# A decoder on one core: rotary attentions that start their batches after the first chunk, and a linear attention that makes the next pair's values before this pair's mix

## The chip, the core and the metric

The kernel runs on one core of one Trainium2 chip, in one launch. The metric is device time in microseconds (us), taken as the median of several executions. Times in the rows are those of one profiled execution, counted from the start of its span.

## What is computed

The reference is a decoder of four layers on x of shape 32 x 56 x 128 (32 batches, 56 tokens, 128 features), each layer with a self-attention, a cross-attention to a context of 1500 tokens, and a feed-forward part. The change touches two of the self-attentions.

Layer 2, a linear attention with decay (16 heads of 32 features):

```python
def step(carry, qkv):
    S_K, C_QV, G = carry
    q_t, k_t, v_t = qkv
    C_prev = GAMMA * C_QV
    k_C = jnp.einsum('bhk,bhkv->bhv', k_t, C_prev)
    G = GAMMA * G + k_t[..., :, None] * k_C[..., None, :]
    S_K = GAMMA * S_K + k_t[..., :, None] * k_t[..., None, :]
    C_QV = C_prev + q_t[..., :, None] * v_t[..., None, :]
    S_C = jnp.einsum('bhij,bhjv->bhiv', S_K, C_QV)
    o_t = jnp.einsum('bhk,bhkv->bhv', q_t, S_C - G)
    return ((S_K, C_QV, G), o_t)
```

Layer 3, two rotary attentions one after the other (16 heads of 8 features), the first global with a latent for keys and values, the second local with a window of 32:

```python
q, k = (rope(q, BASE), rope(k, BASE))
q, k = (qk_norm(q), qk_norm(k))          # x * rsqrt(mean(x*x) + EPS), per head
...
scores = jnp.einsum('bhqd,bhkd->bhqk', q, k) / np.sqrt(HD)
scores = jnp.where(mask, scores, -1e+30)
out = jnp.einsum('bhqk,bhkd->bhqd', softmax(scores), v) @ wo
...
x = x + global_latent_attn(rmsnorm(x, norm1_w), ...)
x = x + local_gqa_attn(rmsnorm(x, norm2_w), ...)
```

## The kernel before

The kernel is a chain of stages. Each stage opens a block in which every engine has its own instruction list, written out by hand and tied together by semaphores; the block ends with a barrier of all engines. Tokens lie with the 128 features in the partitions and batches and tokens along the free axis. The 32 batches are four chunks of eight (`CH` = 4, `CB` = 8) for norms and projections, and 16 pairs in the linear attention.

**Linear attention** (`linear_attention_2`, L2105). The step-by-step recurrence is computed as matrix products over the 56 tokens. In the loop over n from -1 to 15 TensorE runs, in this order, `make_products(n + 1)` (L2180, 64 matmuls, 32 partitions each), `mix_masked(n)` (L2192), the `projection(n)` of queries or keys of a later group of four batches, if there is one (L2163), `mix_values(n)` (L2210), `make_values(n + 1)` (L2199), and after every fourth pair `project_out` (L2218). A float32 matmul shows as two records. Which other engine stands between two of them: VectorE masks the products twice into `lhs` and `rhs` (L2294) and copies the masked mixing, times the decay, into `mixing` (L2299, semaphore `mixing_kept`); ScalarE copies the projection out of PSUM (`keep_made`, L2254, `made_kept`), the mix (`keep_mixed`, L2263, `mixed_kept`) and the values (`keep_values`, L2259, `v_kept`). PSUM is tight: projection and mix share banks 6 and 7 (`MADE`), so the mix waits for `made_kept`; masked mixing and values share bank 4, so `make_values` waits for `mixing_kept`. In `projection(n)` there is work for n = -1 to 12.

**Rotary attention** (`rotary_attention`, L2332), called once with tag `g_` (global) and once with `l_` (local). Eight units (`UNITS` = 8: queries and keys of each of four chunks) are projected (L2397), rotated on VectorE (`rope`, L2549 to L2553), squared, and their roots are taken on ScalarE (L2479 to L2487). Then VectorE multiplies all eight by their inverse roots: `normalise_unit` (L2560 one operation for queries, L2563 two for keys). Only then does its loop over the batches begin. For each batch t TensorE makes the values (L2414) and the scores (L2424) of batch t, and the mix of batch t - 2 with its sums (L2439); VectorE scales the scores and adds the mask (`add_mask`, L2570); ScalarE takes exponentials (L2502); GpSimd spreads the queries of a batch over the heads ahead of the scores (L2533). Every fourth batch VectorE takes a reciprocal (L2576) and scales the mix (L2578); every eighth, from t = 11 on, TensorE projects a chunk out (L2446) and VectorE adds it (L2584). The scores of batch b wait until the units of its own chunk are normalised (`3 * (b // CB) + 3` counts of `normed`), use PSUM bank b % 3, and wait for the mask of batch b - 3; `mix_values(b)` waits for the exponential of batch b.

Of the kernel before, what the change touches and what calls it, by code (L numbers as in the profile page):

```python
# [12 lines left out]
B = 32  # L13
# [2091 lines left out]
def linear_attention_2(chip):  # L2105
# [11 lines left out]
    with ExitStack() as own:  # L2117
# [38 lines left out]
        @block.tensor  # L2156
        def _(pe):
            def project(g, queries):
                wait(pe, "made_kept", number(g, queries))
                wait(pe, "mixed_kept", 2 * (g - 2) + 1 + (not queries))  # L2160
                whole = wq if queries else wk
                for j in range(HJ):
                    mm = nc.tensor.matmul(ps[:, MADE + j // 2, GC * (j % 2):GC * (j % 2) + GC], whole[:, P * j:P * j + P], xn[:, GB * g:GB * g + GB, 0:S],  # L2163
                                          start=True, stop=True)
                mm.then_inc(s["made"], 1)

            def make_products(n):
                g = n // 2
                pe.wait_ge(s["made_kept"], 2 * g + 2)
                if n == 0:  # L2170
                    pe.wait_ge(s["cleared"], 1)
                wait(pe, "lhs_done", n)
                wait(pe, "rhs_done", n)
                for j in range(HJ):
                    for b in range(2):
                        cols = slice(S * (2 * (n % 2) + b), S * (2 * (n % 2) + b) + S)
                        for head in range(HG):
                            r = slice(DH * head, DH * head + DH)
                            for twice in range(2):
                                mm = nc.tensor.matmul(ps[64 * twice:64 * twice + S, head, S * (HJ * b + j):S * (HJ * b + j) + S], k[g % 2][r, j, cols],  # L2180
                                                      q[g % 2][r, j, cols], start=True, stop=True)
                mm.then_inc(s["products_done"], 1)

            def mix_masked(n):
                pe.wait_ge(s["rhs_done"], n + 1)
                pe.wait_ge(s["lhs_done"], n + 1)
                pe.wait_ge(s["v_kept"], n + 1)
                wait(pe, "added", (n - 1) // 4)
                for h in range(HX):
                    for b in range(2):  # L2190
                        at = HJ * b + h // HG
                        mm = nc.tensor.matmul(ps[64 * b:64 * b + S, MIXING + h // 8, S * (h % 8):S * (h % 8) + S], lhs[n % 2][:, h % HG, at, :],  # L2192
                                              rhs[n % 2][:, h % HG, at, :], start=True, stop=True)
                mm.then_inc(s["mixing_done"], 1)

            def make_values(n):
                wait(pe, "mixing_kept", n)
                for b in range(2):
                    mm = nc.tensor.matmul(ps[64 * b:64 * b + 64, VALUES, :], xn[:, 2 * n + b, :], wv[:], start=True, stop=True)  # L2199
                mm.then_inc(s["v_done"], 1)  # L2200

            def mix_values(n):
                pe.wait_ge(s["mixing_kept"], n + 1)
                last = projection(n)
                pe.wait_ge(s["made_kept"], number(*last) + 1 if last else 2 * GROUPS)
                for j in range(HJ):
                    for head in range(HG):
                        for b in range(2):
                            h, r = HG * j + head, slice(64 * b, 64 * b + S)
                            mm = nc.tensor.matmul(ps[DH * head:DH * head + DH, MADE + b, S * j:S * j + S], v[n % 2][r, DH * h:DH * h + DH],  # L2210
                                                  mixing[r, h // 8, h % 8, :], start=True, stop=True)
                mm.then_inc(s["mixed"], 1)

            def project_out(c):
                pe.wait_ge(s["mixed_kept"], 4 * c + 4)
                wait(pe, "mixing_kept", min(4 * c + 5, NP_))
                for j in range(HJ):
                    mm = nc.tensor.matmul(ps[:, OUT, 0:CT], wo[:, j, :], mixed[:, j, CB * c:CB * c + CB, :], start=(j == 0), stop=(j == HJ - 1))  # L2218
                mm.then_inc(s["projected"], 1)

            for c in range(CH):
                norm.centre(pe, c)
            for c in range(CH):
                norm.power(pe, c)
            pe.wait_ge(s["queries_landed"], 2 * 16)
            norm.wait_scaled(pe, 0)
            norm.wait_scaled(pe, 3)
            project(0, True)
            project(0, False)
            pe.wait_ge(s["values_landed"], 16)  # L2230
            for n in range(-1, NP_):
                if n + 1 < NP_:
                    make_products(n + 1)
                if n >= 0:
                    mix_masked(n)
                part = projection(n)
                if part:
                    project(*part)
                if n >= 0:
                    mix_values(n)  # L2240
                if n + 1 < NP_:
                    make_values(n + 1)
                if n > 0 and n % 4 == 0:
                    if n == 4:
                        pe.wait_ge(s["out_landed"], 16)
                    project_out(n // 4 - 1)
            project_out(CH - 1)

        @block.scalar
        def _(act):  # L2250
            def keep_made(g, queries):
                wait(act, "products_done", 2 * (g - 1))
                act.wait_ge(s["made"], number(g, queries) + 1)
                nc.scalar.copy((q if queries else k)[g % 2].rearrange("p (a h) c -> p a (h c)", h=2), ps[:, MADE:MADE + 2, 0:2 * GC]).then_inc(s["made_kept"], 1)  # L2254

            def keep_values(n):
                act.wait_ge(s["v_done"], n + 1)
                wait(act, "mixed", n - 1)
                nc.scalar.copy(v[n % 2][:], ps[:, VALUES, :]).then_inc(s["v_kept"], 1)  # L2259

            def keep_mixed(n):
                act.wait_ge(s["mixed"], n + 1)
                nc.scalar.copy(mixed[:, :, 2 * n:2 * n + 2, :].rearrange("p j b s -> p b j s"),  # L2263
                               ps[:, MADE:MADE + 2, 0:GC].rearrange("p b (j s) -> p b j s", s=S)).then_inc(s["mixed_kept"], 1)

            nc.scalar.preload_act_table_set("natural_log")
            for c in range(CH):
                norm.square(act, c)
            for c in range(CH):
                norm.log(act, c)  # L2270
            for c in range(CH):
                norm.inverse(act, c)
            keep_made(0, True)
            keep_made(0, False)
            for n in range(-1, NP_):
                part = projection(n)
                if part:
                    keep_made(*part)
                if n >= 0:
                    keep_mixed(n)  # L2280
                if n + 1 < NP_:
                    keep_values(n + 1)

        @block.gpsimd
        def _(pool):
# [4 lines left out]
        def _(dve):  # L2290
# [17 lines left out]
                norm.scale(dve, c)  # L2308
            for c in range(CH):
                norm.wait_scaled(dve, c)  # L2310
            nc.vector.memset(ps[:, 0:HG, :], 0.0)
            nc.vector.memset(ps[:, MIXING:MIXING + 2, :], 0.0).then_inc(s["cleared"], 1)
            dve.wait_ge(s["masks_landed"], 3 * 16)
            for n in range(-1, NP_):
                if n + 1 < NP_:
# [16 lines left out]
def rotary_attention(chip, tag, latent, last):  # L2332
# [10 lines left out]
    with ExitStack() as own:  # L2343
# [36 lines left out]
        def _(pe):  # L2380
# [37 lines left out]
            def scores(b):  # L2418
                pe.wait_ge(s["normed"], 3 * (b // CB) + 3)
                pe.wait_ge(s["diag_ready"], b + 1)  # L2420
                if b == 0:
                    pe.wait_ge(s["squared"], UNITS)
                wait(pe, "masked", b - 2)
                nc.tensor.matmul(ps[:, b % 3, 0:CT], k_parity[:, b].rearrange("p k s -> p (k s)"), diag[b % 3].rearrange("p j s -> p (j s)"),  # L2424
                                 start=True, stop=True).then_inc(s["scores_done"], 1)
# [119 lines left out]
        def _(dve):  # L2545
# [9 lines left out]
            def normalise_unit(n):  # L2555
                c, queries = unit(n)
                dve.wait_ge(s["root"], n + 1)
                wait(dve, "roped", n + 1)
                if queries:
                    nc.vector.tensor_tensor(qn[:, chunk[c], :], norm.by_batch(roped[n][:]), norm.by_batch(root[n][:]), ALU.mult).then_inc(s["normed"], 1)  # L2560
                else:
# [29 lines left out]
                norm.scale(dve, c)  # L2591
            for n in range(UNITS):
                rope(n)
            for n in range(UNITS):
                normalise_unit(n)
            for t in range(B + 2):
                if t < B:
                    add_mask(t)
                if t % QUAD == 1 and t > QUAD:
                    scale_mix((t - QUAD) // QUAD)  # L2600
                if t % CB == 4 and CB < t < B:
# [198 lines left out]
```

## Time and profile before

| | |
|---|---|
| median of 3 runs | 4232.51 us (4217.76 to 4238.39) |
| profiled execution, own time | 4240.81 us |
| span of the profiled execution | 4239.0 us |
| TensorE matmuls, share of the span | 3631.5 us, 86% |
| VectorE | 2559.1 us, 60% |
| ScalarE | 2099.3 us, 50% |
| GpSimd | 1553.1 us, 37% |
| instructions of TensorE's queue, fetched | 365 packets, 5.98 MB |
| linear attention | 1562 to 1755 us, matmuls 143.54 of 193 us, granted clock 0.91 |
| global rotary attention | 2793 to 2917 us, matmuls 106.61 of 124 us, granted clock 0.81 |
| local rotary attention | 2917 to 3029 us, matmuls 93.56 of 112 us, granted clock 0.90 |

The granted clock (PEclk) is TensorE's clock as a share of 2.4 GHz; 0.50 is 1.2 GHz. "issue" as a releaser means that the engine waited for nothing that the profile shows. PE is a matmul, PEld the weight load ahead of it, DVE is VectorE, ACT ScalarE, POOL GpSimd.

### The profile page before, as it was taken

Reading aid. Unit: us, or ns where it says so; the run is one execution under the profiler, and the core shown is the slowest. Engines: PE = TensorE matmul, PEld = TensorE weight load, DVE = VectorE, ACT = ScalarE, POOL = GpSimd, SP = SyncE. Lnnn points to the kernel's source line nnn. Section 1 sums busy time; section 2 is a strip of 40 time slices with the busy share of each in tenths; the row PEclk is TensorE's granted clock in tenths of the full one; section 3 lists DMA queues with packets and bytes.
Section 4 is the critical chain, followed back from the end, with each engine's and each line's share of the span. In section 5 each row is a group of like instructions: output and inputs, shape, how many; then the busy total and the mean of one; then the engine's idle time right before and its main releaser. Section 6 shows DMA issues by size and latency. Waiting matters only on the chain. (4 is left out here: it accounts for less than half of the span.)

```text
span 4239.0 us, 113125 instructions
## 1 busy us (share of the span) xinstructions
PE 3631.5 (86%) x48174; PEld 2493.0 (59%) x48174; DVE 2559.1 (60%) x4447; ACT 2099.3 (50%) x2832; POOL 1553.1 (37%) x1827
## 2 busy tenths in 40 slices
PE   7976459999997887799999988978899999983698
PEld 5654227777775445477777754434477777761475
DVE  4522568877774445578777753345578777756543
ACT  3344437766664232267666652344376666651010
POOL 1100037667661000267667620012476676620000
PEclk9998779999998899999999988988899999995798
DMA  4062045655651430356655621100356556520575
GB/s 147 2 252 104 2 108 148 151 145 147 156 140 37 97 85 4 93 140 151 154 141 149 156 50 55 54 7 8 85 138 155 149 140 159 150 57 1 141 194 130
DMA packets 203247, 464.39 MB, mean 110 GB/s; under 512 B 87486, under 2 KB 94398, under 8 KB 202590
## 3 DMA queue, kind: packets, MB, share of 16 engines
q1 hardware_dynamic: 200622, 455.30, 41.4%
q8 instruction: 365, 5.98, 0.6%
q10 hardware_dynamic: 2160, 2.29, 0.2%
q14 instruction: 100, 0.82, 0.1%
HBM read 212.72 MB, written 1.72 MB: 51 GB/s over the span
## 5 line engine op out<-in xcount | busy, mean ns | idle before, releaser
L1435 DVE TENSOR_REDUCE x_bank_top<-ps 112x1 f32<-112x500 f32 x2304 | 1419.2, 672 | 469.8 <-PE ps L1151 463.3
L1287 ACT ACTIVATE x_probs_t<-ps 128x1344 f32<-128x1344 f32 x768 | 991.8, 1291 | 211.3 <-PE ps L1168 206.8
L1168 PEld LDWEIGHTS ps<-x_queries,x_keys 128*128 128x128 bf16 x9216 | 488.1, 98 | 330.4 <-issue 150.3
L1151 PE MATMUL ps<-x_keys,x_queries 96*112 96x500 bf16 x2304 | 633.8, 381 | 24.7 <-DMA x_keys<-x_key_part 15.2
L1168 PE MATMUL ps<-x_queries,x_keys 128*128 128x112 bf16 x9216 | 584.2, 213 | 38.8 <-ACT x_probs_t L1287 36.6
L1181 PE MATMUL ps<-x_probs_t,x_values 128*32 128x112 f32 x18432 | 490.5, 263 | 5.5 <-ACT x_probs_t L1287 4.1
L1181 PEld LDWEIGHTS ps<-x_probs_t,x_values 128*32 128x32 f32 x18432 | 443.3, 111 | 70.2 <-issue 65.2
L1368 POOL TENSOR_TENSOR x_key_part<-x_key_whole,x_nothing 128x500 bf16<-128x500 f32 x270 | 337.2, 1249 | 255.9 <-ACT x_key_whole L1272 255.9
L1372 POOL TENSOR_TENSOR x_key_part<-x_key_left,x_nothing 128x500 bf16<-128x500 f32 x270 | 340.4, 1261 | 21.2
L1139 PE MATMUL ps<-x_wv,x_ctx_t 128*128 128x128 f32 (+1 forms) x2304 | 329.3, 286 | 10.4 <-issue 10.4
L1151 PEld LDWEIGHTS ps<-x_keys,x_queries 96*112 96x112 bf16 x2304 | 258.9, 131 | 128.0 <-DVE x_bank_top L1435 37.1
L1374 POOL TENSOR_TENSOR x_key_part<-x_key_left,x_key_part 128x500 bf16<-128x500 f32 x270 | 311.3, 1153 | 21.2
L1370 POOL TENSOR_TENSOR x_key_left<-x_key_whole,x_key_part 128x500 f32<-128x500 f32 x270 | 307.1, 1137 | 21.2
L1388 POOL MEMSET x_nothing<- 128x500 f32 x3 | 1.5, 515 | 812.7 <-issue 812.7
L1139 PEld LDWEIGHTS ps<-x_wv,x_ctx_t 128*128 128x128 f32 (+1 forms) x2304 | 281.3, 191 | 20.8 <-issue 13.8
L1125 PE MATMUL ps<-x_ctx_t,x_wk 128*128 128x500 f32 x540 | 272.4, 585 | 0.0
L1292 ACT COPY x_mixed<-ps 128x112 f32<-128x112 f32 x192 | 48.5, 253 | 377.0 <-PE ps L1181 376.0
L1272 ACT ACTIVATE x_key_whole<-ps,x_bk 128x500 f32<-128x500 f32 x270 | 182.9, 677 | 99.9 <-PE ps L1125 99.9
L1658 ACT ACTIVATE e_silu<-ps 128x448 f32<-128x448 f32 x192 | 104.5, 544 | 247.8 <-PE ps L1631 247.8
L1631 PE MATMUL ps<-xn_lead,e_w 128*128 128x448 f32 x512 | 223.9, 544 | 3.0 <-DMA e_share<-m_weight_rows 3.0
L1278 ACT COPY x_values<-ps 128x512 f32<-128x512 f32 x288 | 168.3, 585 | 56.3 <-PE ps L1139 56.2
L1637 PE MATMUL ps<-e_hidden,e_w 128*128 128x448 f32 x384 | 181.5, 554 | 9.1 <-DVE e_hidden L1676 5.0
(455 smaller groups left out, 4521.8 us busy)
## 6 DMA issues: line engine op xcount, KB each, us to landing
x_keys<-x_key_part SPq DMA_DIRECT2D x1143, 192.0 KB, 3.7
x_ctx_t<-in_ctx_t SPq DMA_DIRECT2D x96, 750.0 KB, 6.1
cm_ctx_n<-in_ctx_n SPq DMA_DIRECT2D x32, 768.0 KB, 6.0
cm_ctx_t<-in_ctx_t SPq DMA_DIRECT2D x32, 750.0 KB, 8.3
e_share<-m_weight_scratch SPq DMA_DIRECT2D x32, 490.0 KB
e_spread_out<-m_slot_scratch SPq DMA_DIRECT2D x32, 490.0 KB
x_queries<-x_query_part SPq DMA_DIRECT2D x558, 28.0 KB, 2.7
e_share<-m_weight_rows SPq DMA_DIRECT2D x32, 448.0 KB, 6.1
```

The source lines that it names most:

```text
L1125: nc.tensor.matmul(ps[:, TURNS, 0:KB], wk[:], ctx_t[i % CONTEXTS][:, KB * n:KB * n + KB], start=True, stop=True).then_inc(k_done, 1)
L1139: mm = nc.tensor.matmul(ps[0:ROWS[k], TURNS, P * c:P * c + P], ctx_t[i % CONTEXTS][:, CHUNK[k]], wv[:], start=True, stop=True)
L1151: nc.tensor.matmul(ps[0:RW, n, 0:KB], queries[i // 2 % 2][0:TALL, p, i % 2, :], keys[i % 2][0:TALL, p, KB * n:KB * n + KB], start=True, st ...
L1168: mm = nc.tensor.matmul(ps[:, TURNED + c // VC, RW * (c % VC):RW * (c % VC) + RW], keys[i % 2][:, p, KT * c:KT * c + KT], queries[i // 2 % ...
L1181: mm = nc.tensor.matmul(ps[32 * g:32 * g + 32, MIX, RW * h:RW * h + RW], values[i % 2][0:ROWS[c], c, (PF + 1) * p:(PF + 1) * p + 32], prob ...
L1287: nc.scalar.activation(probs_t[PROBS[p]].rearrange("k (n c) r -> k n (c r)", c=VC), ps[:, TURNED:TURNED + VR, 0:VC * RW], ACT.Exp, scale=s ...
L1368: nc.gpsimd.tensor_tensor(part[0][:, cols], key_whole[n][:], nothing[:], ALU.add).then_inc(k_high, 1)
L1370: nc.gpsimd.tensor_tensor(key_left[:], key_whole[n][:], part[0][:, cols], ALU.subtract).then_inc(k_rest, 1)
L1372: nc.gpsimd.tensor_tensor(part[1][:, cols], key_left[:], nothing[:], ALU.add).then_inc(k_mid, 1)
L1374: nc.gpsimd.tensor_tensor(part[2][:, cols], key_left[:], part[1][:, cols], ALU.subtract).then_inc(k_low, 1)
L1435: nc.vector.tensor_reduce(bank_top[0:RW, p, n:n + 1], ps[0:RW, n, 0:KB], AX_X, ALU.max).then_inc(topped, 1)
L1631: mm = nc.tensor.matmul(ps[:, 4 + 2 * (n % 2) + m, 0:CT], w[u][:, s, m, :], tokens[c], start=True, stop=True)
```

## The change

In the linear attention `make_values(n + 1)` on TensorE and `keep_values(n + 1)` on ScalarE move ahead of `mix_values(n)` and `keep_mixed(n)`, a wait for the mixed copy of the pair before is added, and two zero fills of PSUM swap places. In the rotary attentions only units 0 and 1 are normalised before the batches; units 2 to 7 are normalised behind the masks of batches 1, 3, 9, 11, 17 and 19. A wait of the first scores for all squares is dropped, and units 0 and 1 wait for all rotations.

```diff
             def mix_values(n):
                 pe.wait_ge(s["mixing_kept"], n + 1)
+                wait(pe, "mixed_kept", n)
                 last = projection(n)
...
                 part = projection(n)
                 if part:
                     project(*part)
+                if n + 1 < NP_:
+                    make_values(n + 1)
                 if n >= 0:
                     mix_values(n)
-                if n + 1 < NP_:
-                    make_values(n + 1)
...
                 part = projection(n)
                 if part:
                     keep_made(*part)
+                if n + 1 < NP_:
+                    keep_values(n + 1)
                 if n >= 0:
                     keep_mixed(n)
-                if n + 1 < NP_:
-                    keep_values(n + 1)
...
-            nc.vector.memset(ps[:, 0:HG, :], 0.0)
-            nc.vector.memset(ps[:, MIXING:MIXING + 2, :], 0.0).then_inc(s["cleared"], 1)
+            nc.vector.memset(ps[:, MIXING:MIXING + 2, :], 0.0)
+            nc.vector.memset(ps[:, 0:HG, :], 0.0).then_inc(s["cleared"], 1)
...
             def scores(b):
                 pe.wait_ge(s["normed"], 3 * (b // CB) + 3)
                 pe.wait_ge(s["diag_ready"], b + 1)
-                if b == 0:
-                    pe.wait_ge(s["squared"], UNITS)
                 wait(pe, "masked", b - 2)
...
             def normalise_unit(n):
                 c, queries = unit(n)
                 dve.wait_ge(s["root"], n + 1)
-                wait(dve, "roped", n + 1)
+                if n < 2:
+                    dve.wait_ge(s["roped"], UNITS)
...
             for n in range(UNITS):
                 rope(n)
-            for n in range(UNITS):
-                normalise_unit(n)
+            normalise_unit(0)
+            normalise_unit(1)
             for t in range(B + 2):
                 if t < B:
                     add_mask(t)
+                if t % CB in (1, 3) and t < B - CB:
+                    normalise_unit(2 * (t // CB + 1) + t % CB // 2)
                 if t % QUAD == 1 and t > QUAD:
                     scale_mix((t - QUAD) // QUAD)
```

## Rows read from the trace of the kernel before

**Rows 1.** Timeline, linear attention: start, duration, instruction, [idle before <-releaser]

```profile
1609.42 0.84 PE L2210 MATMUL ps<-la_mixing,la_v 56*32 56x56 f32 x64 [1.15 <-ACT la_q L2254]
...
1610.19 1.08 PE L2199 MATMUL ps<-la_wv,xn_lead 128*64 128x512 f32 x4
...
1613.17 0.76 PE L2180 MATMUL ps<-la_q,la_k 32*56 32x56 f32 x51 [0.94 <-issue]
...
1613.86 1.87 PE L2192 MATMUL ps<-la_rhs,la_lhs 128*56 128x56 f32 x64
...
1615.90 1.08 DVE L2299 TENSOR_TENSOR la_mixing<-ps,la_decay 128x896 f32<-128x896 f32 x1
...
1617.52 0.91 ACT L2254 COPY la_k<-ps 128x896 f32<-128x896 f32 x1 [5.62 <-PE ps L2163]
...
1618.57 0.96 PE L2210 MATMUL ps<-la_mixing,la_v 56*32 56x56 f32 x64 [1.14 <-ACT la_k L2254]
...
1622.05 0.88 PE L2180 MATMUL ps<-la_q,la_k 32*56 32x56 f32 x65 [0.72 <-issue]
```

**Rows 2.** Groups by line, linear attention: busy, mean | idle, releasers

```profile
L2192 PE MATMUL ps<-la_rhs,la_lhs 128*56 128x56 f32 x1024 | 33.2, 222 | 9.8 <-issue 8.9 <-ACT la_v L2259 0.9
...
L2180 PE MATMUL ps<-la_q,la_k 32*56 32x56 f32 x1920 | 25.6, 226 | 10.5 <-issue 10.3 <-DVE la_rhs L2294 0.2
...
L2210 PE MATMUL ps<-la_mixing,la_v 56*32 56x56 f32 x1024 | 13.9, 227 | 18.6 <-ACT la_k L2254 8.2 <-ACT la_q L2254 6.9 <-DVE la_mixing L2299 3.5
```

**Rows 3.** DMA traffic of 1601 to 1617 us in 40 slices (all instruction packets)

```profile
GB/s 0 41 0 0 0 0 0 0 0 0 0 41 0 0 0 0 0 0 0 0 0 0 0 0 41 0 0 0 0 0 0 0 0 41 0 0 0 0 0 0
```

**Rows 4.** Timeline, global rotary attention, before its first mix

```profile
2831.61 1.86 PE L2424 MATMUL ps<-g_diag,g_k_parity 128*128 128x448 f32 x2 [4.78 <-DVE g_k_parity L2563]
...
2832.76 2.63 DVE L2563 SCALAR_TENSOR_TENSOR g_k_parity<-g_roped,g_tables,g_root 128x448 f32<-128x448 f32 x2
...
2840.18 1.67 DVE L2570 SCALAR_TENSOR_TENSOR g_probs<-ps,g_tables 128x448 f32<-128x448 f32 x3
...
2841.46 0.60 PE L2439 MATMUL ps<-g_probs,g_values 128*32 128x56 f32 x16 [4.37 <-ACT g_probs L2502]
```

**Rows 5.** Timeline, local rotary attention, its first mix

```profile
2964.86 0.41 PE L2439 MATMUL ps<-l_probs,l_values 128*32 128x56 f32 x16 [4.58 <-ACT l_probs L2502]
```

**Rows 6.** Windows, global rotary attention (columns: length, busy by engine, PEclk, DMA)

```profile
2835.50:2839.00 3.50, 1.59 (x7) 0.49 (x6) 3.50 (x5) 0.00 (x0) 2.66 (x2) 0.99 0.00 0
...
2842.00:2872.00 30.00, 30.00 (x360) 14.13 (x354) 9.46 (x13) 8.35 (x30) 7.94 (x9) 0.50 0.01 2
2873.00:2912.00 39.00, 39.00 (x746) 19.15 (x748) 22.45 (x33) 15.43 (x59) 15.93 (x17) 1.00 0.01 3
```

**Rows 7.** Timeline, global rotary attention, steps at both clock levels

```profile
2842.36 0.69 PE L2414 MATMUL ps<-g_w,g_low 32*64 32x128 f32 x4
...
2872.24 1.42 PE L2446 MATMUL ps<-g_mix,g_w 128*128 128x448 f32 x2
...
2893.35 1.02 PE L2424 MATMUL ps<-g_diag,g_k_parity 128*128 128x448 f32 x2
...
2895.19 1.02 PE L2424 MATMUL ps<-g_diag,g_k_parity 128*128 128x448 f32 x2
```

**Rows 8.** Windows, local rotary attention, the first step after the first mix

```profile
2965.50:2968.50 3.00, 3.00 (x37) 1.38 (x38) 0.50 (x1) 1.02 (x5) 0.39 (x1) 0.50 0.00 0
```

**Rows 9.** Groups by line, VectorE, global rotary attention, 2842 to 2912 us

```profile
L2570 DVE SCALAR_TENSOR_TENSOR g_probs<-ps,g_tables 128x448 f32<-128x448 f32 x29 | 18.1, 623 | 37.3 <-PE ps L2424 37.3
L2576 DVE RECIPROCAL g_inverse<-ps 128x224 f32<-128x224 f32 x7 | 10.9, 1558 | 0.6 <-PE ps L2439 0.6
```

**Rows 10.** Timeline, linear attention, last rounds

```profile
1737.89 1.50 PE L2192 MATMUL ps<-la_rhs,la_lhs 128*56 128x56 f32 x49 [1.76 <-issue]
...
1744.46 3.24 PE L2192 MATMUL ps<-la_rhs,la_lhs 128*56 128x56 f32 x64 [0.89 <-ACT la_v L2259]
```

**Rows 11.** Windows, linear attention, where its clock is low

```profile
1742.00:1746.00 4.00, 3.11 (x37) 1.57 (x35) 0.45 (x1) 0.82 (x2) 0.00 (x0) 0.50 0.02 4
```

## The prediction, made before the change was run

> **What bounds the kernel now.** The change touches three stages that run one after the other: the linear attention and the two rotary attentions. Each ends in a barrier and none loads ahead for the next, so what a stage saves, the kernel saves. I read the timeline of the engines in each stage first, then the groups by line with what ended their idle time, then the granted clock by stretch.
>
> In the linear attention every pair n goes round this loop on TensorE: products of pair n+1, masked mixing of pair n, a projection (for n = 0 to 12), the mix with the values of pair n, the values of pair n+1. A round takes 9.15 us, from the mix at 1609.42 to the next at 1618.57 [rows 1]. Two kinds of hole show. The first: TensorE waits 1.14 us ahead of the mix, released by ScalarE's copy of the projection, 0.91 us [rows 1]. Over the 13 rounds with a projection these holes sum to 8.2 + 6.9 = 15.1 us [rows 2]. The second: in the middle of the products TensorE stops for 0.94 us (until 1613.17), one round later for 0.72 us (until 1622.05), and no releaser is named [rows 1]. Products and masked mixing together lose 10.3 + 8.9 = 19.2 us in this way [rows 2], more than the first kind. A round has 128 records of products (1920/15), 64 of masked mixing, 64 of the mix (1024/16 each [rows 2]), 8 of the projection and 4 of the values: 268. The stop has 51 product records behind it in one round and 65 in the next, so two stops are 254 records apart: they are periodic in the instruction stream, not in time. In the 16 us from 1601 all packets are fetches of instructions; they start near 1601.6, 1605.6, 1610.8 and 1614.4 us, two a round [rows 3]. I read the stops as TensorE waiting for its next block of instructions. The block that ends the stop at 1613.17 was fetched from 1610.8 on, 1.4 us after the mix began.
>
> In the rotary attentions eight units (queries and keys of four chunks) are normalised on VectorE before the first mask is added. In the global one TensorE has made three scores and then stands still for 4.37 us until 2841.46, because the first mask comes at 2840.18, behind six more units [rows 4]; in the local one the hole is 4.58 us until 2964.86 [rows 5]. What follows costs more than the hole: the granted clock is 0.99 just before it, 0.50 from 2842 to 2872 and 1.00 from 2873 on [rows 6]. TensorE is busy all through the slow stretch, and yet stays at 1.2 GHz until its first output projection at 2872.24. A step (one batch) takes (2872.24 - 2842.36)/9 = 3.32 us there, and 2895.19 - 2893.35 = 1.84 us at 2.4 GHz [rows 7].
>
> **The change part by part: rotary attentions.** (1) Units 2 to 7 go behind the masks of batches 1, 3, 9, 11, 17 and 19. VectorE's work is the same, only its order moves. Behind unit 1 it can add the mask of batch 0 as soon as the scores are there: 2831.61 + 1.86 = 2833.5 [rows 4] in place of 2840.18. The exponential takes another 0.6 us, so the first mix can start right behind the third scores, which end at 2841.46 - 4.37 = 2837.09. The hole goes: 4.3 us. (2) Without it I expect the clock to stay at the 0.99 which the scores had brought [rows 6]. Nine steps then take 9 x 1.84 = 16.6 us in place of 29.9: 13.3 us. Bounds: 0 (the clock is low all the same) and 13.3; the nearest row is the stretch from 2873 on, where the same steps hold 1.00, so I take 13.3. Global: 17.6 us. (3) Local: the hole of 4.5 us, and one step at 0.50 [rows 8] of 3.3 us that becomes 1.84: 6.0 us. There the clock came back after one step, so there is less to win.
>
> What hides the moved units: a mask takes 0.62 us and every fourth step has a reciprocal of 1.56 us [rows 9] and a scaling of at most 0.6. A mix needs the mask of two steps before, so a mask may be late by 2 x 1.84 - 0.6 - 0.6 = 2.4 us before TensorE waits. A query unit is one operation, a key unit two, of up to 1.35 us each beside GpSimd's spreading of the queries (2.63 us for two [rows 4]). The worst place is batch 9: 0.62 + 1.35 + 1.56 + 0.6 = 4.1 us, the next mask is 2.3 us late, still within 2.4. If that cover is gone, six places in each of two stages cost up to 1.35 us, 16 us in all; I take 0. Behind a moved unit on VectorE only masks and scalings are queued. GpSimd and the scores wait for units 2 and 3 at batch 8, some four steps after they are done. The dropped wait for the squares was met long before, the wait for all rotations is met in program order, and the two zero fills that swap places end together, long before the products need them: nothing for all three.
>
> **The change part by part: linear attention.** The values of pair n+1 (1.08 us [rows 1]) move ahead of the mix of pair n, under ScalarE's copy. They wait for VectorE's masked copy, which ends at 1615.90 + 1.08 = 1616.98, while the projection ends at 1618.57 - 1.14 = 1617.43: met. The new wait, for the mixed copy of the round before, is met nearly a round early. On ScalarE the copy of the values goes ahead of the copy of the mix, for which nobody waits before the next round's projection. With full cover this gives 13 x 1.0 = 13 us, the upper bound. But the mix itself still starts when ScalarE's copy is done, as far behind the projection as before, and the block that ends the stop is fetched from there on. The products come 1.0 us sooner and meet the same block. I followed the stop through the 13 rounds, 14 records earlier in each: in seven the stop just grows by 1 us to about 1.9 us (0 gained, 0.4 in one of them); three have an output projection in between and gain the full 1.0 us; in three the end of the block falls around the wait itself, and up to 1.8 us are won. Sum: 0.4 + 3.0 + 5.4 = 8.8 us.
>
> The Trainium skill has a rule that speaks against this part (Advanced Engine Details and Errata, section ISA Cache): instructions are cached in lines of 256, and there are only two lines. The trace agrees, since 254 matmul records and as many weight loads lie between two stops, which is two lines. By that rule alone the two lines that hold mix, products and masked mixing take one fetch each however tightly they are packed, and this part would give near 0 instead of 13.
>
> Against the 8.8 us stands the clock: around a stop of 1.76 us (until 1737.89) it fell, and the masked mixing of the next round took 3.24 us [rows 10] at 0.50 [rows 11] where it takes 1.87 [rows 1]. If three of the seven long stops do that, at some 1.6 us each, 4.8 us are lost. I take 4 us, with bounds of 13 and -5.
>
> **Sum.** 17.6 + 6.0 + 4.0 = 27.6 us off. The profiled execution took 4240.81 us, which makes 4213.2. It lies 8.3 us above the median of 4232.51, from where the sum gives 4204.9. Nothing tells which stages hold these 8.3 us; I take 4207.
>
> **Rivals.** (a) Full cover in the linear attention, 13 us in place of 4: 4198. For it: the holes behind the copy are plain. Against: the periodic stops. 0.13.
> (b) The clock of the global attention does not hold: it stays low until the first output projection, 13.3 us less: 4220. For it: nine busy steps did not lift it. Against: it did rise during the scores, and what comes before them is unchanged. 0.17.
> (c) VectorE becomes late: the moved units push masks past the 2.4 us, 9 of the 16 us: 4216. 0.10.
> (d) The change does not do what it says: the first mix waits for something other than the mask, such as ScalarE's roots, and holes and slow steps stay. Only 4 us are left: 4231. Against: the row of the first mask. 0.06.
> (e) Slower: in the linear attention the long stops take the clock to 1.2 GHz in round after round. Masked mixing then costs 1.4 us more; projection (1615.73 to 1617.43), values and mix, 3.6 us together [rows 1], by the same factor of 1.7 another 2.5; the products perhaps 0.6. About 1.2 us of it hides in the stop: 3.3 us a round. It turns the 23.6 us of the rotary attentions around from the eighth round on; in all 13 it is 43 us: 4232.5 - 23.6 + 43 = 4252. 0.04.
> The forecast keeps 0.50.
>
> Rival (e) is the one for which the Trainium skill has a name (TensorE: Matmul & The Clock Gate, section A second HAM failure mode: psum-queue depth-cycling): short idle stretches between groups of matmuls let the clock swing between its two levels. The rows show one such fall in this stage, so (e) keeps a small chance and not none.
>
> **How the numbers follow.** The forecast's own spread is 4198 to 4216, with the linear term between 13 and -5. With (a), (b) and (c) the range is 4193 to 4222; it leaves out (d), (e) and some of the edges. A measurement of this kernel tells 0.5% (21 us) from no change, so faster begins below 4211.3: 0.40 of the forecast's 0.50, all of (a), some of (b) and (c), together 0.60. Slower: (e), 0.04. The rest, 0.36, is within 0.5%.
>
> **What would show it.** The first mix of each rotary attention right behind the third scores, granted clock 1.00 from there on, nine steps of 1.84 us, stages of about 106 us each. In the linear attention the holes behind ScalarE's copy near 0, and the stops without a releaser grown from 19 to about 26 us. If these stops do not grow, the fetch step is wrong; if a mask releases TensorE around batches 9 to 12, the cover is wrong; if the global attention reads 0.50 until its first output projection, step (2) is wrong.

## The result and the profile after

| | before | after |
|---|---|---|
| median of 22 runs each, same chip | 4236.76 us (4217.76 to 4255.11) | 4225.60 us (4215.63 to 4242.23) |
| profiled execution, own time | 4240.81 us | 4235.50 us |
| linear attention, in the profiled execution | 193.2 us | 191.4 us |
| both rotary attentions, likewise | 237.4 us | 217.7 us |

The ratio is 0.9977, with a 95% interval of 0.9967 to 0.9987: about 10 us faster, within the 0.5% that the prediction set as its bound. It had forecast 27.6 us and a range that ended at 4222. The 20 us of the rotary pair do not all arrive in the profiled execution's own time, because the experts' part of its last mixture (from its first load of weights to the first store of the output) took 291 us where the profiled one of before took 278; the change doesn't touch it, and over the profiles of this study it lies anywhere from 265 to 291, with or without either part. A stage here lasts from its first load to the first load of the next one, or to the first store of the output where nothing follows. The signs that the prediction named, in order:

The timeline of the kernel after, global rotary attention, in the columns of [rows 4] (scores are L2423 here, the mix L2438, the values L2415, the mask L2570, normalising L2560 and L2563):

```profile
2832.29 1.86 PE L2423 MATMUL ps<-g_diag,g_k_parity 128*128 128x448 f32 x2 [4.78 <-DVE g_k_parity L2563]
...
2834.19 0.62 DVE L2570 SCALAR_TENSOR_TENSOR g_probs<-ps,g_tables 128x448 f32<-128x448 f32 x1 [1.96 <-PE ps L2423]
...
2837.11 1.86 PE L2423 MATMUL ps<-g_diag,g_k_parity 128*128 128x448 f32 x2
...
2838.91 0.60 PE L2438 MATMUL ps<-g_probs,g_values 128*32 128x56 f32 x16
...
2842.88 1.58 DVE L2563 SCALAR_TENSOR_TENSOR g_k_parity<-g_roped,g_tables,g_root 128x448 f32<-128x448 f32 x2
...
2843.76 1.22 PE L2423 MATMUL ps<-g_diag,g_k_parity 128*128 128x448 f32 x2
...
2845.43 0.43 PE L2415 MATMUL ps<-g_w,g_low 32*64 32x128 f32 x4
...
2845.80 1.02 PE L2423 MATMUL ps<-g_diag,g_k_parity 128*128 128x448 f32 x2
...
2847.28 0.43 PE L2415 MATMUL ps<-g_w,g_low 32*64 32x128 f32 x4
```

The first mask comes at 2834.19, right behind the first scores, and the first mix at 2838.91, right behind the third scores, with no idle before it; in [rows 4] it waited 4.37 us. The moved units (2842.88) hold nobody up. But the scores at 2832.29 and 2837.11 take 1.86 us, the duration of 1.2 GHz, and the first steps with them. From 2845.43 on a step takes 1.85 us, as hoped. The windows say the same (columns: stretch, length, busy by engine, PEclk, DMA):

```profile
2834.00:2870.00 36.00, 36.00 (x597) 17.41 (x600) 21.08 (x31) 13.66 (x51) 15.91 (x17) 0.86 0.01 2
2870.00:2896.00 26.00, 26.00 (x521) 12.98 (x517) 17.99 (x25) 10.39 (x39) 11.23 (x12) 1.00 0.01 3
1562.00:1753.50 191.50, 150.47 (x4336) 113.18 (x4336) 87.73 (x58) 41.61 (x63) 0.00 (x0) 0.88 0.03 9
```

The last of these rows is the linear attention. TensorE is busy 150.5 us there in place of 143.5, at a granted clock of 0.88 in place of 0.91. Its timeline, in the columns of [rows 1]:

```profile
1611.30 0.76 PE L2180 MATMUL ps<-la_q,la_k 32*56 32x56 f32 x51 [1.64 <-issue]
...
1611.99 3.24 PE L2192 MATMUL ps<-la_rhs,la_lhs 128*56 128x56 f32 x64
...
1616.97 1.08 PE L2199 MATMUL ps<-la_wv,xn_lead 128*64 128x512 f32 x4
1617.13 0.91 ACT L2255 COPY la_k<-ps 128x896 f32<-128x896 f32 x1 [7.86 <-PE ps L2163]
...
1618.32 0.83 PE L2211 MATMUL ps<-la_mixing,la_v 56*32 56x56 f32 x64 [0.27 <-ACT la_k L2255]
...
1621.91 1.05 PE L2180 MATMUL ps<-la_q,la_k 32*56 32x56 f32 x65 [1.97 <-issue]
```

The values (1616.97) now lie over ScalarE's copy, and the mix waits 0.27 us in place of 1.14. The stop among the products is still there, in the same place of the instruction stream (51 product records behind it in one round, 65 in the next, as in [rows 1]); it is 1.64 us where it was 0.94, and 1.97 where it was 0.72. Behind the first of these two the masked mixing takes 3.24 us in place of 1.87. Groups by line over the stretch of the rounds, beside [rows 2]:

```profile
L2192 PE MATMUL ps<-la_rhs,la_lhs 128*56 128x56 f32 x1024 | 39.8, 250 | 6.1 <-issue 5.9
...
L2180 PE MATMUL ps<-la_q,la_k 32*56 32x56 f32 x1920 | 26.6, 235 | 18.9 <-issue 18.7 <-DVE la_rhs L2295 0.2
...
L2199 PE MATMUL ps<-la_wv,xn_lead 128*64 128x512 f32 x64 | 18.2, 647 | 2.4 <-DVE la_mixing L2300 2.4
...
L2211 PE MATMUL ps<-la_mixing,la_v 56*32 56x56 f32 x1024 | 13.4, 217 | 3.0 <-DVE la_mixing L2300 1.2 <-ACT la_k L2255 0.3
```

The idle time ahead of mix and values falls from 18.6 to 3.0 + 2.4 = 5.4 us: 13.2 us won. The stops grow from 8.9 + 10.3 = 19.2 to 5.9 + 18.7 = 24.6 us: 5.4 back. TensorE's busy time grows by 150.47 - 143.54 = 6.9 us, 6.6 of it in the masked mixing (33.2 to 39.8). What is left is 0.9 us, beside 1.8 between the two stage lengths.

### The profile page after: what moved, and what is told of

Read it like the earlier page. It is cut to its first block and busy times, and to the rows that moved or that the text cites. A ratio compares the mean times of both kernels' runs of the same rounds, so it can differ in the third digit from the quotient of the medians.

```text
span 4233.7 us, 113113 instructions
## 1 busy us (share of the span) xinstructions
PE 3635.9 (86%) x48174; PEld 2505.2 (59%) x48174; DVE 2555.3 (60%) x4447; ACT 2097.0 (50%) x2832; POOL 1549.6 (37%) x1827
```

## The experiments

The theories: the prediction's sum, in which the first mix decides nine slow steps and the fetch stops take part of the linear gain; against it, that the gain is made and lost again behind these stages, that the slow steps of before are not a fixed cost, and that the linear attention gains nothing or loses.

**Each part alone.** The linear part is the order of values and mix, its new wait and the swapped zero fills; the rotary part is the rest of the change.

```diff
+                wait(pe, "mixed_kept", n)
...
+                if n + 1 < NP_:
+                    make_values(n + 1)
                 if n >= 0:
                     mix_values(n)
...
+                if n + 1 < NP_:
+                    keep_values(n + 1)
                 if n >= 0:
                     keep_mixed(n)
```

> The linear-attention part of the change alone, on the kernel before. Fetch theory (the stops of TensorE inside the small matmuls end when the next block of instructions has come, and long stops take the clock down): the stage saves 0 to 4 us of its 193, the total is within 0.1% of before. Rival, full cover by ScalarE's copy: 13 us less, 0.3%.

Measured: 4231.16 us, beside 4231.54 for the kernel before; ratio 1.0011 (0.9990 to 1.0033). No gain that can be told from zero, and the 0.3% of full cover lies outside the interval.

> The rotary part alone. In-place theory: both rotary stages together take 216 to 220 us in place of 237, and the total falls by the same 17 to 22 us (0.45%). Rival, given back: the stages fall as much, but the total falls by 8 to 12 us only (0.25%), because the stages behind them (cross attention 3, the last mixture) take longer whenever they start earlier.

Measured: 4222.83 us; ratio 0.9976 (0.9959 to 0.9993). The whole measured gain of the change is in this part: 8.7 us (interval 3 to 17), less than half of the 23.6 us forecast for it. Its rotary pair took 213.1 us in the profile, less than the 216 to 220 expected, and the total fell by about what the rival expected.

**Is it lost behind?** Cross attention 3 and mixture 3 left out, in both kernels.

```diff
-STAGES = [coupled_twist, ..., rotary_attention_3, CROSS[2], mixture_3]
+STAGES = [coupled_twist, ..., rotary_attention_3]
```

> The kernel before, without the last cross attention and the last mixture: the output is what stands behind the rotary attentions. It should take 3031 to 3038 us. Only its difference to the next run counts. In-place theory: the next run is 19 to 24 us faster. If the rotary gain were itself smaller in most executions than in the one profiled: 8 to 14 us.

> The changed kernel, without the last cross attention and the last mixture, as the run before. In-place theory: 19 to 24 us faster than that run, so that what is missing in the whole kernel is lost in the two stages left out here. Rival, smaller gain in place: 8 to 14 us faster, and nothing is lost behind.

Measured: 3031.57 us before (3025.57 to 3041.97, 5 runs), 3021.97 after (3018.36 to 3028.95, 5 runs): 9.6 us less, as in the whole kernel. That speaks for a gain that is small where it is made, but the two sets of five runs overlap, and drawn again at random from themselves their medians differ by anything from 2 to 20 us. A loss behind isn't excluded: the next stage, cross attention 3, took 788.3 to 791.7 us in the four whole profiles without the rotary part and 790.4 to 791.8 in the six with it, means 789.4 and 791.3, and the experts' part scatters too widely to tell. In the profiles the rotary pair took 227.4 us in the cut kernel before. That is the same code as the 237.4 us of its whole profile.

**The rotary pair four times.** Of the list of stages only the rotary pair is left, four times in a row, behind the first layer's self-attention and context mixing, which take the first 380 us or so; names are made unique, nothing else changes.

```diff
-STAGES = [coupled_twist, gated_recurrence, ...]
+STAGES = [rotary_attention_3] * 4
```

> Only the first layer's self-attention and context mixing, then the pair of rotary attentions of the kernel before, four times over (eight attentions), and nothing else. It samples how often the clock is low in the batches. If every global attention is like the one profiled (nine steps at half clock) a pair takes 237 us each time. Luck theory: the four pairs differ by 10 us and more, with a mean near 230.

> The same with the changed rotary attentions. In-place theory from the profile pair: 19.7 us less for each pair, 79 us for the four. Luck theory: the holes of 4.4 us go in every attention (35 us), and the low clock goes only where it was low before: 10 to 14 us a pair, 40 to 56 us for the four, with some pairs still holding slow steps at the start.

Measured: 1360.74 us (1350.21 to 1363.84) against 1298.68 (1296.42 to 1299.60), 62 us less or 15.5 a pair, between the 40 to 56 us and the 79 us of the two expectations. Windows of the first two of the four pairs before the change, then of the 30 us behind the first mix in the first three (a pair is some 15 us longer here than in the whole kernel, since the next input is normalised before the next pair's first load):

```profile
386.20:639.00 252.80, 210.17 (x2584) 98.54 (x2584) 133.39 (x192) 113.13 (x290) 67.01 (x78) 0.84 0.02 7
639.00:881.40 242.40, 199.76 (x2584) 94.00 (x2584) 133.04 (x192) 112.31 (x291) 66.87 (x78) 0.88 0.02 8
...
438.00:468.00 30.00, 30.00 (x351) 14.02 (x343) 9.52 (x13) 8.24 (x29) 8.19 (x9) 0.50 0.01 2
691.00:721.00 30.00, 30.00 (x574) 14.96 (x574) 15.23 (x23) 11.79 (x45) 13.58 (x15) 0.95 0.01 3
934.00:964.00 30.00, 30.00 (x573) 14.99 (x574) 15.87 (x23) 12.03 (x46) 14.04 (x15) 0.96 0.01 3
```

The same code, with 30 us of TensorE busy each time, holds 1.2 GHz through the whole stretch once and leaves it early the other times. The timeline of the second pair shows how early (scores are L2426, the mix L2441):

```profile
684.30 1.02 PE L2426 MATMUL ps<-g_diag,g_k_parity 128*128 128x448 f32 x2
...
689.86 0.60 PE L2441 MATMUL ps<-g_probs,g_values 128*32 128x56 f32 x16 [4.54 <-ACT g_probs L2504]
...
691.38 1.86 PE L2426 MATMUL ps<-g_diag,g_k_parity 128*128 128x448 f32 x2
...
694.43 1.02 PE L2426 MATMUL ps<-g_diag,g_k_parity 128*128 128x448 f32 x2
```

After the same third scores at full clock and a stop of 4.54 us, one step is slow and the next is not. So the nine slow steps of [rows 7] are one of two cases, and only the hole and a step or two are in all of them. The short case comes in another form too: in the cut kernel before, and in one of the four runs at the end, all three first scores take 1.86 us, and the clock rises within the second step after the hole. All five executions of the repeated pairs fit this: four took 1360.5 to 1363.8 us at a granted clock of 0.892 to 0.894, one 1350.21 us at 0.900, about one slow case less. Only one of the five was profiled, so that is a reading of their times. With the change, the stretches of that place read 0.96 and 0.88, neither of them at 0.50 throughout:

```profile
424.00:454.00 30.00, 30.00 (x546) 14.52 (x545) 20.23 (x29) 12.04 (x46) 15.40 (x17) 0.96 0.01 2
655.00:685.00 30.00, 30.00 (x508) 14.46 (x507) 19.26 (x28) 11.20 (x42) 13.99 (x16) 0.88 0.01 2
```

Batches, from the first scores to the end of the last output projection: global 85.3 or 73.9 us before, 67.5 to 70.7 after; local 73.7 to 74.2 before, 66.8 to 68.2 after.

In 5 of the 11 global attentions profiled with the change, the third scores are at full clock and it stays until the last mix (67.5 to 67.7 us in all). One of them, from the run of the changed kernel again below (lines as in the first timeline):

```profile
2833.61 1.76 PE L2423 MATMUL ps<-g_diag,g_k_parity 128*128 128x448 f32 x2
...
2835.67 1.02 PE L2423 MATMUL ps<-g_diag,g_k_parity 128*128 128x448 f32 x2
2836.62 0.40 PE L2438 MATMUL ps<-g_probs,g_values 128*32 128x56 f32 x16
```

In the other six the third scores still take 1.86 us, and the clock rises one step later (five of them, 69.0 us) or two (the profile above, 70.7 us). No stretch like the 30 us at 0.50 is in any of the eleven.

**The linear attention four times**, in the same way.

```diff
+STAGES = [linear_attention_2] * 4
```

> Only the first layer's self-attention and context mixing, then the linear attention of the kernel before, four times over. Four stages of 190 to 193 us each.

> The same with the changed linear attention. Fetch theory: 0 to 3 us less for each stage, at most 12 us for the four, with stops of about 1.9 us where there were 0.9 us, and the clock falling to half behind several of them. Rival, full cover: 13 us each, 52 us for the four.

Measured: 1130.18 us (1119.71 to 1137.17, 6 runs) against 1152.18 (1142.88 to 1157.46, 5 runs): 22 us more, 5.5 a stage, where at most 12 us less had been expected. Repeated in this way, the part alone makes the stage slower, through the clock as expected, but by more. Groups by line over the four stages, before the part and then with it:

```profile
L2193 PE MATMUL ps<-la_rhs,la_lhs 128*56 128x56 f32 x4096 | 130.7, 221 | 37.4 <-issue 31.4 <-ACT la_v L2260 3.5 <-DVE la_lhs L2295 2.5
...
L2181 PE MATMUL ps<-la_q,la_k 32*56 32x56 f32 x8192 | 108.0, 227 | 50.1 <-issue 46.5 <-DVE la_rhs L2295 3.6
...
L2211 PE MATMUL ps<-la_mixing,la_v 56*32 56x56 f32 x4096 | 53.9, 217 | 74.1 <-ACT la_k L2255 32.0 <-ACT la_q L2255 27.4 <-DVE la_mixing L2300 14.6
```

```profile
L2193 PE MATMUL ps<-la_rhs,la_lhs 128*56 128x56 f32 x4096 | 169.3, 259 | 25.5 <-issue 22.6 <-DVE la_lhs L2296 2.4
...
L2181 PE MATMUL ps<-la_q,la_k 32*56 32x56 f32 x8192 | 115.2, 240 | 89.9 <-issue 86.5 <-DVE la_rhs L2296 3.3
...
L2200 PE MATMUL ps<-la_wv,xn_lead 128*64 128x512 f32 x256 | 73.3, 652 | 9.9 <-DVE la_mixing L2301 9.9
...
L2212 PE MATMUL ps<-la_mixing,la_v 56*32 56x56 f32 x4096 | 54.7, 221 | 11.5 <-DVE la_mixing L2301 4.7 <-ACT la_k L2256 0.4
```

Idle time ahead of mix and values: 74.1 before, 11.5 + 9.9 = 21.4 with the part, 52.7 won. Stops: 31.4 + 46.5 = 77.9 to 22.6 + 86.5 = 109.1, 31.2 lost. Masked mixing: 38.6 us longer. Windows over the same stretch, one of each kernel:

```profile
373.00:1120.00 747.00, 554.77 (x17344) 409.71 (x17344) 349.23 (x231) 166.37 (x248) 0.00 (x0) 0.96 0.03 9
```

```profile
372.90:1146.00 773.10, 606.67 (x17344) 458.75 (x17344) 351.12 (x231) 166.27 (x248) 0.00 (x0) 0.87 0.03 9
```

The same 17344 records take 51.9 us longer, at 0.87 in place of 0.96. So -52.7 + 31.2 + 51.9 = +30.4, beside +26.1 between the windows. In the timeline falls come right behind stops; 38 of the 64 rounds have more than 2.3 us of masked mixing, where before the part 4 have. Two of them (with the part, TensorE only; at full clock the masked mixing is 1.87):

```profile
606.96 0.66 PE L2181 MATMUL ps<-la_q,la_k 32*56 32x56 f32 x29 [1.59 <-issue]
607.54 2.94 PE L2193 MATMUL ps<-la_rhs,la_lhs 128*56 128x56 f32 x64
...
616.82 0.95 PE L2181 MATMUL ps<-la_q,la_k 32*56 32x56 f32 x43 [1.62 <-issue]
617.69 2.99 PE L2193 MATMUL ps<-la_rhs,la_lhs 128*56 128x56 f32 x64
```

**With half of the products.** The products are made once, not for both halves of the partitions, which takes 64 records and as many weight loads out of a round; half of the products that the reference needs are then missing.

```diff
-                            for twice in range(2):
+                            for twice in range(1):
```

> As the run with four linear attentions of the kernel before, but the products are made for one half of the partitions only (the second of the two copies of every product is left out, 32 of the 64 matmuls of a round). A round then has 204 matmul records, 1.6 blocks of instructions in place of 2.1. Fetch theory: the stops without a releaser fall well below the 20 us a stage of the full version.

> The same cut in the changed linear attention. Fetch theory: with room between the block ends the values hidden under ScalarE's copy are a gain again, 5 to 12 us less for each stage than in the run before (20 to 48 us for the four), where the full version lost 5 us a stage. Rival, the order itself is bad (a wait of the reordered copies on ScalarE or VectorE): still slower than the run before.

Measured: 1023.79 us (1022.53 to 1026.54, 4 runs) against 1017.02 (1012.43 to 1022.78, 4 runs): 6.8 us less, 1.7 a stage. The sign turned, as expected, and the size (20 to 48 us) was missed by far: fewer instructions did not free the wait's full worth. Without the part the stops did fall well below 20 us a stage, to 21.1 / 4 = 5.3. Groups by line, without the part and then with it:

```profile
L2193 PE MATMUL ps<-la_rhs,la_lhs 128*56 128x56 f32 x4096 | 124.7, 218 | 8.1 <-issue 4.1 <-ACT la_v L2260 3.6
...
L2181 PE MATMUL ps<-la_q,la_k 32*56 32x56 f32 x4096 | 72.2, 217 | 21.4 <-issue 17.0 <-DVE la_rhs L2295 4.3
```

```profile
L2193 PE MATMUL ps<-la_rhs,la_lhs 128*56 128x56 f32 x4096 | 135.4, 226 | 26.7 <-issue 26.2
...
L2181 PE MATMUL ps<-la_q,la_k 32*56 32x56 f32 x4096 | 71.4, 215 | 33.0 <-issue 26.2 <-DVE la_rhs L2296 6.8
```

The stops grow from 21.1 to 52.4 us, by 31.3, as they grew by 31.2 with all products. The granted clock is 0.96 and 0.95, and TensorE's busy time grows by 7.5 us only (508.99 to 516.52 in the windows). So of the two costs the stops stayed and most of the clock's went, and with it the loss of 5.5 us a stage. Not all of it went: the profiled executions differ by 14.2 us, 7.4 more than the medians, and the one with the part was the fastest of its four. The granted clock of the other three was 0.938 to 0.950, that of the three without the part 0.960 to 0.965. By estimate (7.5 + 7.4) the clock cost some 15 us in the medians, beside 51.9 with all products.

**Again, in one session.** The change and its rotary part alone, on the same chip.

> The changed kernel once more, beside the next run on the same chip. From the parts: 15.5 us less from the rotary attentions and 5.5 us more from the linear one, 10 us (0.24%) faster than before.

> The rotary part alone once more. If the two parts add up, 15 us (0.36%) faster than before and 5 us faster than the run before this one. If the linear part costs nothing in the whole kernel, the two are equal.

Measured: 4216.05 us for the change, ratio 0.9973 (0.9953 to 0.9993); 4214.64 us for the rotary part alone, ratio 0.9973 (0.9955 to 0.9991), both of 12 runs. The linear part adds nothing that these times can tell from zero, and the rotary part alone is not shown to be better than the whole change; the 5 us between the two that the sum of the parts had expected came out as 1.4. But the granted clock tells the two apart: its median over a whole execution is 0.931 with the change and 0.9345 with the rotary part alone. In the first session it was 0.932 for the kernel before (23 runs) and 0.9285 with the linear part alone.

**Four more executions**, one of each kernel, for the stage lengths in place.

> A further look at the linear part alone, for two stage times: its rotary attentions are those of before. Luck theory: the batches of the global attention take either about 74 us or about 85 us, and 85 in a minority of executions. Rival, a fixed loss: 85 us each time.

> As the run before: global batches 74 or 85 us; the changed linear attention between 187 and 196 us.

> A further look at the rotary part alone: the batches of the changed global attention take 67 to 71 us each time, never above 75; the linear attention of before takes 185 to 193 us.

> As the run before: 67 to 71 us for the global batches, 185 to 193 us for the linear attention of before.

Measured: 4244.02, 4222.80, 4211.62 and 4225.05 us. The first two have the same untouched rotary stages. The windows of the 30 us behind the first mix, of the first and of the second:

```profile
2846.00:2876.00 30.00, 30.00 (x340) 14.10 (x340) 9.52 (x13) 8.13 (x27) 8.43 (x9) 0.50 0.00 1
```

```profile
2850.00:2880.00 30.00, 30.00 (x563) 14.94 (x565) 14.87 (x22) 11.63 (x44) 13.23 (x15) 0.93 0.01 3
```

Their pairs took 240.4 and 227.2 us. All stage lengths of whole and cut kernels together:

| stage | without its part of the change | with it |
|---|---|---|
| rotary pair | 237.4, 240.3, 227.4, 240.4, 227.2; mean 234.5 | 217.7, 213.1, 218.6, 213.3, 218.6, 218.6, 218.4; mean 216.9 |
| linear attention | 193.2, 189.9, 192.7, 186.0, 192.6, 193.8; mean 191.4 | 191.4, 187.2, 195.9, 195.3, 194.9, 197.9; mean 193.8 |

The lengths of the linear attention overlap, TensorE's busy time in it doesn't: 140.7 to 143.8 us in the six profiles without the part, 149.0 to 155.2 in the six with it (means 142.7 and 152.6). The windows of the two ends, the rotary part alone (again) and the second of the linear part's two executions:

```profile
1560.20:1746.20 186.00, 140.69 (x4336) 103.42 (x4336) 87.47 (x58) 41.57 (x62) 0.00 (x0) 0.94 0.03 9
```

```profile
1563.90:1761.90 198.00, 155.24 (x4336) 117.36 (x4337) 87.97 (x58) 41.65 (x63) 0.00 (x0) 0.84 0.03 9
```

## Why the prediction was right or wrong

**The hole, (1).** Right. It is gone in every profile with the rotary part, and the local attention's too; its batches went from 73.7 to 68.2 us in the first pair of profiles, 5.5 where (3) had 6.0, and to 66.8 in all the others, 6.9.

**The nine slow steps, (2).** This is the step that failed. It priced 13.3 us from one profiled execution and took the 0.50 of [rows 6] for what the hole does. The four pairs showed two cases of the same code: batches of 85.3 us, in 3 of 5 whole or cut kernels and in 1 of 4 repeated pairs, and of 73.9 us. Against the second case there are only 3.2 to 6.4 us to win, the hole included. The bound of 0 was written down, but for a change that fails to help, not for a baseline that isn't always slow.

The mechanism itself holds where the slow case is met. There the clock rises 3.7 to 3.9 us behind the start of the first scores; in the five changed executions in which it rises at that same place it stays, and 85.3 - 67.6 = 17.7 us is what (1) and (2) had added up. (The kernel before can rise there too and still take 73.9, as three of its repeated pairs do.) What was taken as fixed and isn't is also where the clock rises: in the changed kernel's own profile all three scores and the first steps ran at 1.2 GHz, and it rose within the scores at 2843.76 (1.22 us, between the 1.86 and the 1.02 of the two levels), where [rows 6] reads 0.99 from 2835.5 on. So even the pair of profiles that had the slow case before won 85.3 - 70.7 = 14.6 us in the global batches, not 17.6. Rival (b), with 13.3 us less to win than the forecast (14.3 left, beside the 11.2 between the medians), came nearest to the size, but not by its mechanism: in the changed kernel the clock doesn't wait for the output projection.

The rotary parts give 15.5 us (four pairs), or 234.5 - 216.9 = 17.6 us (mean of few profiles), in place of 23.6. In the whole kernel the rotary part alone measured 8.7 and 11.9 us, with intervals of 3 to 17 and 4 to 19.

The Trainium skill has this kind of variation (TensorE: Matmul & The Clock Gate, section What's actually happening): the same kernel has another number of slow matmuls from run to run. The runs agree on that it varies; here it is 11.4 us in the middle of a kernel, batches of 73.9 or 85.3.

**VectorE's cover, rival (c).** The cover held. In the first profile after, all mixes of each rotary attention together wait 0.4 us, and the batches with the change are the shortest ones of all (66.8 to 70.7 us).

**Linear attention.** The holes went as forecast, and the stops grew from 19.2 to 24.6 us where the prediction said about 26: what the fetch step says of the stops stands. That they are fetches is still the reading of [rows 3]; that they shrank with fewer instructions speaks for it, and no run moved the fetches alone. The values do wait for VectorE's copy, which it had as met, 2.4 us in all; but the mix waits that much less for it (3.5 to 1.2 us), so it costs nothing. What failed is the size of the term for the clock: 4.8 us, from three long stops. The fall came more often: 6.9 us of busy time in the profiled pair, 152.6 - 142.7 = 9.9 over all profiles in place, and 51.9 / 4 = 13 us a stage in the repeated one. The term was a gain of 4 us. The runs show a ratio of 1.0011 in place, which is anything from a gain of 4 to a loss of 14 us, and a loss of 5.5 us a stage when the stage is repeated. That is rival (e)'s mechanism at a fraction of its price: the masked mixing lost 38.6 / 4 = 9.7 us a stage, slow in whole or in part in 38 of 64 rounds, and not in all. It had 0.04, with the single fall of [rows 10] as its evidence; an edit that lengthens every such stop deserved more.

That the two runs with half of the products have the stops' growth (31.3 us) and not the loss shows that the clock makes the difference between a small gain and a loss. Which stops bring a fall can be counted in the four traces with repeated linear attentions, over TensorE's idle stretches that began at full clock within a stage: a fall came within or right behind 41 of 51 of over 1.75 us, 12 of 66 between 1.25 and 1.75 us, and 7 of 269 between 0.5 and 1.25 us. These are counts of this loop; no run set the length of a stop by itself.

**Sum.** 15.5 of the rotary part, less 2.4 (stage lengths in place) to 5.5 (repeated) in the linear attention: 10 to 13 us, beside 11.2 between the medians. The agreement is in part luck, since in the whole kernel the two parts measured 8.7 to 11.9 us and nothing, both known to some 7 us only. Whether a few us are lost behind isn't settled: the cut kernels' 9.6 us speak against much, the some 2 us of cross attention 3 for a little.

**Open.** How often the slow case comes in the kernel before, which sets the rotary part's gain between some 10 us (73.9 before) and 25 us (85.3 before); what decides it; and the balance of the linear part in place, which is within the scatter, though its cost in busy time is not.

## What to carry to other kernels

A stretch at the low clock in one profile is a case, not a cost: look at the same stage in several executions, or repeat the stage in one launch, before pricing an edit by it. Ahead of hiding a wait among small matmuls, ask whether a periodic stop without a releaser follows, because it takes up what the wait gives, and a longer stop can cost the clock as well. A stage repeated four times told a 5.5 us effect apart which twelve runs of the whole kernel could not.

## What was not expected of the hardware

TensorE was busy without a gap for 30 us and stayed at 1.2 GHz (0.50 in [rows 6] and in two profiles above), and in the next pair of the same launch it left that level after one step. And packing a loop tighter made the same 17344 matmul records 9% longer (554.77 to 606.67 us), since the clock fell from 0.96 to 0.87. The Trainium skill names such swings (TensorE: Matmul & The Clock Gate, section A second HAM failure mode: psum-queue depth-cycling) for short idle stretches between groups of matmuls; the trace agrees, with stops of 1.6 us and masked mixing of 2.94 us behind them where 1.87 is the full clock's.
